# Earlier key roots, page gather and stores ahead of the loop, late rotations spread over eight tiles, and 19 unused products on TensorE

### What is the reference?

```python
w = weights[conditions]                        # one 32 x 32 matrix per sequence
x = x + einsum('bct,bcd->bdt', x, w)           # layer 0
q, k, v = x @ Wq, x @ Wk, x @ Wv               # 8 heads of q, 4 of k and v, 32 wide
q, k = rope(rms(q)), rope(rms(k))              # pos = kv_len + token
blk = block_tables[pos // 16]; off = pos % 16
k_blocks[blk, :, off, :] = k                   # new rows are written into the paged cache
v_blocks[blk, :, off, :] = v
k_all, v_all = k_blocks[block_tables], v_blocks[block_tables]
scores = q . k_all / 16, window of the last 128 positions, causal
x = x + (softmax(scores) @ v_all) @ Wo
```

### Which lines change?

- ScalarE takes the roots of the first three key chunks earlier (`KEY_STEPS`), and one unused Sqrt stands behind the sines.
- VectorE makes Q's tables and looks up the pages ahead of the second key chunk, and handles the last two key chunks behind `lhs_set` instead of before it.
- GpSimd gathers the base pages of j=1 between the scatters of tiles 19 and 20 instead of behind them all.
- The merged pages are stored by ScalarE's queue, in three pairs among its squares of Q, instead of by SyncE's.
- VectorE rotates groups 3 and 4 of Q one merge pair earlier each.
- The late tiles of Q are rotated one in each of the first eight tiles of the loop instead of two in each of the first four; so the loop proper begins at tile 8 instead of tile 4.
- TensorE multiplies the identity with 512 columns of constants 19 times, into PSUM bank 7, which nothing reads from them: 4 when seven groups of Q are done, 6 when K's first pages are in, 1 when half of them is turned, and 3, 3, 1, 1 behind the scores of stages 0 to 3.

```diff
--- before.py
+++ after.py
@@ -148,6 +148,7 @@
         match, miss = cut(SLOTS), cut(SLOTS)
         ss, sd = cut(HD), cut(HD)
         row_of, row_shifted, lost, rep_row, bits = cut(WR * BLOCK), cut(WR * BLOCK), cut(WR * BLOCK), cut(WR), cut(4)
+        ACT_ONE = cut(1)
         covered = cut(WR * BLOCK)
         assert used[0] <= 608
         n_cols = [0]
@@ -271,10 +272,11 @@
 
         KEY_CHUNKS = ((0, 4), (4, 12), (12, 20), (20, 28), (28, NT))
         KC = len(KEY_CHUNKS)
-        KEY_STEPS = ((5, 12), (13, 16), (21, 24), (29, 31), (None, None))
+        KEY_STEPS = ((5, 7), (13, 15), (21, 23), (29, 31), (None, None))
 
         QC, QN = 8, NT // 8
         Q_ORDER = (0, 1, 2, 6, 3, 7, 4, 5)
+        MERGED_AT = (5, 6, 7)
         Q_LATE = (6, 7)
         Q_AT = [Q_ORDER.index(n) for n in range(QC)]
         Q_TILES = [QN * n + k for n in Q_ORDER for k in range(QN)]
@@ -352,9 +354,6 @@
             sp.wait_ge(lhs_set, 1)
             for j in ORDER:
                 sp.dma_start(*read_back(j)).then_inc(rows_back[j], 16)
-            for i, (kv, j) in enumerate(LAYS):
-                sp.wait_ge(laid, i + 1)
-                sp.dma_start(upd[kv][P * j:P * (j + 1), :], BASE[j][kv]).then_inc((upd_k_stored, upd_v_stored)[kv][j], 16)
             out_tiles = out.rearrange("(j s) c t -> j (s c) t", s=TPS)
             with sp.Fori(0, NG) as g:
                 for b2 in range(2):
@@ -404,9 +403,10 @@
             pool.wait_ge(tables_q, 4)
             pool.wait_ge(matched, BACK)
             get_base(2)
-            put_rows(12, NT)
+            put_rows(12, 20)
             pool.wait_ge(l0_done, NT)
             get_base(1)
+            put_rows(20, NT)
 
             def gather_cache(g, buf, got, cache):
                 pool.indirect_dma_start(buf[g % 2], None, cache.rearrange("n g o d -> n (g o d)"),
@@ -648,14 +648,12 @@
             dve.tensor_copy(row_idx, PS[6][:, 128:128 + NT]).then_inc(row_set, 1)
             dve.wait_ge(tables_k, 4)
             rope_keys(0)
-            rope_keys(1)
             for part in table_parts(COS_Q, SIN_Q, 0):
                 dve.tensor_tensor(*part, ALU.mult).then_inc(tables_q, 1)
             pages_of(0, BACK)
+            rope_keys(1)
+            writers_of(0, 5)
             rope_keys(2)
-            writers_of(0, 5)
-            rope_keys(3)
-            rope_keys(4)
             writers_of(5, BACK)
             dve.wait_ge(dve_step, steps[0])
 
@@ -668,6 +666,8 @@
             link(dve.tensor_scalar(miss, match, 0.0, SKIP, ALU.is_equal, ALU.mult))
             link(dve.scalar_tensor_tensor(blk[:, 0:SLOTS], match, -1.0, miss, ALU.add, ALU.add))
             dve.tensor_tensor(lhs[1], blk.unsqueeze(1).to_broadcast([P, 8, PADDED]), place, ALU.mult).then_inc(lhs_set, 1)
+            rope_keys(3)
+            rope_keys(4)
 
             def turn_q(n, b2):
 
@@ -739,15 +739,15 @@
             rotate_q(1)
             rotate_q(2)
             only_sum_q(6)
+            rotate_q(3)
             for i in range(0, 2):
                 lay_back(i)
-            rotate_q(3)
+            only_sum_q(7)
             for i in range(2, 4):
                 lay_back(i)
-            only_sum_q(7)
+            rotate_q(4)
             for i in range(4, 6):
                 lay_back(i)
-            rotate_q(4)
             rotate_q(5)
             dve.tensor_copy(REPEAT.rearrange("p (r t) -> p r t", t=T),
                             c("eye_t").unsqueeze(1).to_broadcast([P, P // T, T])).then_inc(repeat_set, 1)
@@ -823,11 +823,10 @@
 
             for half in range(2):
                 turn(KG, KT, k_in, kt_set, 0, 0, half)
-            for n in range(4):
-                stage(n, n, 0)
-                for k in range(2 * n, 2 * n + 2):
-                    rotate_late(k)
-            with dve.Fori(1, NT // 4 - 1) as i:
+            for n in range(8):
+                stage(n, n % 4, n // 4)
+                rotate_late(n)
+            with dve.Fori(2, NT // 4 - 1) as i:
                 for m in range(4):
                     stage(4 * i + m, m, i)
             for n in range(NT - 4, NT + 3):
@@ -849,6 +848,7 @@
             act.wait_ge(angles, 1)
             act.activation(ANG[1], ANG[0], ACT.Sin).then_inc(sines, 1)
             act.activation(ANG[2], ANG[0], ACT.Sin, scale=0.5).then_inc(sines, 1)
+            act.activation(ACT_ONE, c("eps"), ACT.Sqrt)
 
             def keep_x1(j):
 
@@ -906,6 +906,13 @@
                 act.wait_ge(q_summed, n + 1)
                 act.activation(sd, ss, ACT.Sqrt, bias=c("eps"), scale=1.0 / HD).then_inc(q_root, 1)
 
+            def store_merged(k):
+
+                for i in range(2 * k, 2 * k + 2):
+                    kv, j = LAYS[i]
+                    act.wait_ge(laid, i + 1)
+                    act.dma_start(upd[kv][P * j:P * (j + 1), :], BASE[j][kv]).then_inc((upd_k_stored, upd_v_stored)[kv][j], 16)
+
             def square_q(i):
 
                 n = Q_ORDER[i]
@@ -923,6 +930,8 @@
                 if n >= 2:
                     act.wait_ge(q_rstd, n - 1)
                 square_q(n)
+                if n in MERGED_AT:
+                    store_merged(MERGED_AT.index(n))
             root_q(QC - 1)
 
 
@@ -1067,6 +1076,19 @@
                     spread_pages()
 
 
+            def stay_busy(count, bank):
+
+                for _ in range(count):
+                    pe.matmul(PS[bank][:, :], ident, CST[:, 0:512], start=True, stop=True)
+
+            pe.wait_ge(idx_set, 2)
+            pe.wait_ge(q_rstd, QC - 1)
+            stay_busy(4, 7)
+            pe.wait_ge(k_in[0], 32)
+            stay_busy(6, 7)
+            pe.wait_ge(kt_set, 1)
+            stay_busy(1, 7)
+
             def keys_of(buf, g, b2):
 
                 return buf[:, 512 * g + 256 * b2:512 * g + 256 * b2 + KEYS]
@@ -1149,6 +1171,8 @@
                     if m % 4 == 0:
                         pe.wait_ge(kt_set, n + 2)
                     score(j, m)
+                if not loop and j < 4:
+                    stay_busy((3, 3, 1, 1)[j], 7)
                 if loop or 3 <= j < NS + 2:
                     pe.wait_ge(p_kept, j - 2)
                 if loop or 1 <= j < NS + 1:
```

### What did one profiled run look like?

One profiled execution on the slowest core, in us unless ns is written; L12 is line 12 of the kernel. 1 busy time (PEld: TensorE's weight loads), 2 busy tenths in 40 slices (PEclk: granted clock), 3 DMA queues, 4 the chain that ended last, 5 costly groups with the idle time before them and its releaser, 6 DMA issues.

```text
span 415.1 us, 13060 instructions
## 1 busy us (share of the span) xinstructions
PE 347.0 (84%) x5032; PEld 264.7 (64%) x5032; DVE 346.4 (83%) x662; ACT 271.6 (65%) x869; POOL 215.3 (52%) x238
## 2 busy tenths in 40 slices
PE   0489899979431038999999999999999999999996
PEld 0268787758330015777777777777777777777774
DVE  5982489999299969989998998989989989899842
ACT  1247877635222215566787887888878878888782
POOL 5000288777703149347575766757757667575200
PEclk9999999989958555559899999999999999999999
DMA  5998653622999743222244342342333433432001
GB/s 179 226 432 303 213 183 123 242 80 85 361 422 396 295 143 117 73 73 84 82 121 136 109 119 96 101 149 93 110 123 96 128 115 96 131 116 83 28 25 39
DMA packets 28038, 63.61 MB, mean 153 GB/s; under 512 B 12875, under 2 KB 21995, under 8 KB 23184
## 3 DMA queue, kind: packets, MB, share of 16 engines
q0 software_dynamic: 11760, 33.16, 24.9%
q1 hardware_dynamic: 14144, 29.91, 20.3%
q10 hardware_dynamic: 2112, 0.26, 0.7%
HBM read 93.08 MB, written 21.50 MB: 276 GB/s over the span
## 4 chain that ended last, share of the span: by engine, by line
PE 60%; DVE 11%; DMA 11%; issue 8%; POOL 7%; ACT 2%; POOLq 0%; SPq 0%; DVEq 0%
PE bank L1121 16%; PE bank L1087 11%; PE bank L1131 8%; PE bank L1099 8%; PE bank L1108 7%; POOL new_rows L393 6%; PE bank L1079 4%; DMA updated_k<-arena 3%; PE bank L997 3%; DMA arena<-in_k_blocks,ints 3%; DMA arena<-new_rows 2%; DVE arena L761 2%; DVE arena L769 2%; PE bank L992 2%; DMA arena<-updated_k,ints 1%
## 5 line engine op out<-in xcount | busy, mean ns | idle before, releaser
L761 DVE STREAM_TRANSPOSE arena<-arena 128x1024 f32<-128x1024 f32 x64 | 121.3, 1898 | 2.7 <-DMA arena<-updated_k,ints 2.7
L937 ACT ACTIVATE arena<-bank,arena 128x176 f32<-128x176 f32 x256 | 100.0, 407 | 17.0 <-DVE arena L769 16.9
L769 DVE TENSOR_REDUCE arena<-bank 128x2 f32<-128x352 f32 x128 | 60.0, 509 | 23.9 <-PE bank L1087 23.8
L1121 PEld LDWEIGHTS bank<-arena 88*64 88x64 f32 x2048 | 67.7, 142 | 17.1 <-issue 11.2
L1121 PE MATMUL bank<-arena 88*64 88x32 f32 x2048 | 74.8, 228 | 2.8 <-ACT arena L937 2.0
L944 ACT ACTIVATE arena<-bank 88x512 f32<-88x512 f32 x128 | 69.0, 589 | 2.9 <-PE bank L1099 2.9
L950 ACT ACTIVATE arena<-bank 88x512 f32<-88x512 f32 x64 | 38.0, 594 | 40.8 <-PE bank L1108 40.7
L437 POOL TENSOR_SCALAR arena<-consts,small 128x176 f32<-128x176 f32 x32 | 28.6, 893 | 67.7 <-PE bank L1087 67.6
L393 POOL DMA_INDIRECT new_rows<-arena,ints x32 | 37.7, 1177 | 47.8 <-DVE arena L627 38.4
L1087 PE MATMUL bank<-arena 32*64 32x176 f32 x1024 | 57.2, 341 | 0.0
L937 ACT ACTIVATION_READ_ACCUMULATOR arena<-bank,arena 128x1 f32 x256 | 53.0, 207 | 0.0
(11 more groups left out here) (144 smaller groups left out, 524.3 us busy)
## 6 DMA issues: line engine op xcount, KB each, us to landing
arena<-new_rows SPq DMA_DIRECT2D x3, 2048.0 KB, 16.2
x_res<-in_x SPq DMA_DIRECT2D x4, 1024.0 KB, 17.3
out<-arena SPq DMA_DIRECT2D x32, 128.0 KB, 1.7
updated_k<-arena SPq DMA_DIRECT2D x3, 1024.0 KB, 9.3
updated_v<-arena SPq DMA_DIRECT2D x3, 1024.0 KB, 10.4
consts<-in_consts SPq DMA_DIRECT2D x1, 885.5 KB, 5.1
l_rows<-q_rows SPq DMA_DIRECT2D x1, 512.0 KB, 3.1
new_rows<-arena,ints POOLq DMA_INDIRECT x32, 2.8
```

Of the source, the lines that this page charges most:

```text
L761: dve.transpose(turned[p][:, cols].rearrange("p (g k o) -> p g o k", g=G // 2, o=BLOCK), buf[p][:, cols].rearrange("p (g o d) -> p g o d", ...
L769: ins = dve.tensor_reduce(NMAX[m][:, 2 * r:2 * r + 2], S_PS[2 * c_ + r][:, 0:2 * KEYS].rearrange("p (y k) -> p y k", k=KEYS), AX.X, ALU.min)
L937: ins = act.activation(PR[c_][:, u, :], S_PS[2 * c_ + r][:, KEYS * y:KEYS * (y + 1)], ACT.Exp, bias=NMAX[m][:, u:u + 1], scale=-1.0, accum ...
L1121: ins = pe.matmul(O_PS[c_][64 * x:64 * (x + 1), 64 * y + HD * r:64 * y + HD * (r + 1)], PT[m % 4][0:CH, at_:at_ + 64], VR[n2][0:CH, from_: ...
```

### How long did it take before?

| | |
|---|---|
| time, median of 3 runs | 416.73 us (416.40 to 417.08) |
| the profiled execution | 416.93 us, span 415.1 us |
| mean granted clock of TensorE | 0.913 |
| busy: PE, DVE, ACT, POOL | 347.0, 346.4, 271.6, 215.3 us |
| PE / DVE / ACT / POOL, share of the span | 84% / 83% / 65% / 52% |

### What happened to the run time?

Faster: a run takes 0.89% less time than it did.

| | before | after |
|---|---|---|
| time, median of 18 runs each | 416.18 us | 412.52 us |
| ratio, 95% interval | | 0.9911 (0.9891 to 0.9931) |
| profiled execution, its span | 416.93, 415.1 us | 410.87, 409.1 us |
| mean granted clock in it | 0.913 | 0.961 |

The kernel became faster by 0.9%, about 3.7 us; 10.5 us were forecast. Four of the 18 executions after, and none before, took 429.9 to 436.9 us at a mean clock of 0.896 to 0.915; the ratio leaves them out, and with them the mean of all 18 is 416.9 us after against 415.8 before. The two profiled executions lie 6.0 us apart, more than the medians, so differences read between the traces run a little large.

The account below looks back on a forecast made before the run. Up to 147 us a chain through GpSimd and the DMA engines was taken to set the time, and VectorE to limit the first tiles; -11 +4.5 -4 = -10.5 us gave 406 us, range 399 to 413.

Parts of the forecast that it names:

- the 11 us that I had counted on ahead of the loop: Ahead of the loop: VectorE turns the first K at 136 instead of 147.21, 11 us earlier.
- The second chunk's scatters: GpSimd's row scatters: with ScalarE's root five tiles earlier, the second chunk is ready about 6 us before 58.39.
- The gather of the base pages among the scatters: GpSimd's scatters: the gather gives back 3 us, so the rows land about 3.5 us earlier.
- The read-back, alone: Behind the scatters: the first read-back, no longer beside 2 MB, takes about 5 us instead of 9.22.
- Seven products behind K's arrival: TensorE before the first score: they cost about 8 us, partly hidden by turning; first score some 4.5 us late.
- The clock was to be high from there: TensorE from the first score on: high clock, where it had been 0.50 until a rise between 184 and 188.
- VectorE was to limit what that gives: First eight tiles: VectorE needs about 64 us where 16 stages took about 70.5; 4 of 6.5 us counted.
- The danger named: First score and first tiles: clock does not rise under the products, kernel slower at about 422 us; slower 0.08.
- the eleven products counted there: TensorE before the first score, clock not rising: eleven products at 1.7 us delay it by more than 10 us.

Follow-up runs that it names:

- the kernel with the moves undone: The kernel before with late rotations spread over eight tiles and the 19 products, none of the moves: 410.59, 413.32, 417.49 and 435.67 us; ratio 0.9884.

### Why the gain came, and why it was a third of the forecast

**The main cause of what was measured.** The kernel became 0.9% faster because three small gains add up, none of them the 11 us that I had counted on ahead of the loop: about 2.7 us net from a high clock in the first tiles, 1.2 us from the spread of the late rotations, and 2 us from an earlier K, together the 6.0 us between the profiled executions. In each of the loop's 64 stages VectorE first takes the minima of the scores, and the times of these minima divide one profiled execution of each kernel (us):

| | first K turned | first minimum | stages 0 to 16 | stages 16 to 24 | stage 24 to the end |
|---|---|---|---|---|---|
| kernel before | 147.21 | 152.88 | 70.4 | 30.2 | 161.6 |
| moves ahead of the loop alone | 145.93 | 151.61 | 69.7 | 30.2 | 161.7 |
| eight single late rotations alone | 146.20 | 151.88 | 70.9 | 27.9 | 161.6 |
| both, without the products | 145.30 | 150.97 | 70.4 | 28.9 | 161.5 |
| the whole change | 145.18 | 154.06 | 65.6 | 27.9 | 161.6 |

(1) The products lift the clock from 0.50 to 1.00 in the first tiles. Only with them do stages 0 to 16 take 65.6 us. From the first minimum to the end that is worth 5.8 us between the traces with and without them, and it costs 3.1 us ahead of the first minimum: 2.7 us net, about 1 us by the ratios of the times (0.9934 without them, 0.9911 with them, and the intervals overlap). (2) With one late rotation to a tile instead of two, stages 16 to 24 take 27.9 to 28.9 us instead of 30.2, with the products and without them: 1.2 us between the kernel before and the one with all but the products, and 1.0 more with them, which is part of the 5.8. (3) K's first pages are complete 2.0 us earlier in this pair of traces. Over four kernels with all the moves VectorE turned the first K between 144.91 and 145.93, over four with none of them between 146.13 and 147.21: 1.3 us between the means. With the gather of the base pages (`get_base(1)`) alone put back behind all scatters it was 147.22, and the ratio 0.9939 (0.9909 to 0.997) instead of 0.9911, with intervals that overlap.

By the times of whole executions less is shown. The moves with the single rotations, without the products, gave a ratio of 0.9934 (0.9901 to 0.9967). The moves alone gave 0.9964 and the single rotations alone 0.9974, each with an interval that touches 1; the single rotations with the products but without the moves gave 0.9884 (0.9783 to 0.9986), no worse than the whole change. So how the 0.9% divides among the three isn't shown by the times, only by the traces.

**Ahead of the loop 11 us were forecast, with the first K at 136. This is the step that failed: it was 2.0 us, at 145.18.** It failed in each of its parts:

- The second chunk's scatters were put about 6 us before 58.39, since ScalarE's root for the first keys moved up. The first of them ran at 55.93, 2.5 us earlier. I had followed the chain back to the root and moved the root. For the very first scatter the copy that fills `new_rows` then ended last, at 45.32; keys were being scaled from 39.14. The chain names only the wait that ended last, and here the next one ended only 3.6 us earlier (the first scatter had started at 48.89). The second chunk's keys were scaled at 53.90, only 0.7 us earlier than before (54.60), so GpSimd idled for 2.1 us until they were ready.
- The gather of the base pages among the scatters was to delay them by 3 us, so that the rows would land about 3.5 us earlier. It took 4.2 us, and the rows landed 2.2 us later, at 106.05.
- The read-back, alone, was put at about 5 us. It took 7.91. It is not alone: three read-backs of 2 MB are issued together and share the engines. At the 430 GB/s of that stretch 7.91 us is 3.4 MB.
- By these terms the merges could begin near 105 (103.81 less 3.5, and 5 for the read-back), and from there the first K was put at 136. Merging began at 114.05. And the sum followed the wrong resource. From 108 to 136 the DMA engines were busy at 0.92 to 1.05 of their time at 370 to 430 GB/s; read-backs, stores and cache gathers share them. When the last page of K was stored 4.65 us earlier, by another order on VectorE and by SyncE's queue, K's first pages came 1.0 us earlier, since K's gather from the cache, which took 10.73 us then and 6.9 us in the changed kernel, now ended last. The Trainium skill's page DMA: Bandwidth & Descriptors, section Issuing engines are not separate DMA queues, says that DMAs run on the same 16 engines whoever issues them and interleave. The traces agree: stores by ScalarE's queue had a median of 8.8 us to landing for K and 9.0 for V, stores by SyncE's, in the kernel before, 9.3 and 10.4, for 1 MB each.

**Seven products behind K's arrival were to cost about 8 us and make the first score some 4.5 us late: right.** They took 7.78 us, and from K's arrival to the first score it is 8.0 us instead of 4.2, so 3.8 us late. A product of 512 f32 columns took 0.92 us at full clock (three of them in 2.77), against an estimate of 0.85.

**The clock was to be high from there: right**, 0.97 in the 4 us from 148 and 1.00 on to 196, where it had been 0.50 up to 184. The Trainium skill's page TensorE: Matmul & The Clock Gate, section What's actually happening, says that the throttled state is the default and activity releases it; the trace agrees here, with 0.50 while TensorE waited for K and 1.00 under the products. It does not explain the kernel before, where TensorE was busy without a gap from 168 to 184 at 0.50.

**VectorE was to limit what that gives, at about 64 us for the first eight tiles, of which 4 us of gain were counted: right as far as it went, but it stopped too early.** The first 16 stages took 65.6 us instead of 70.4, a gain of 4.8, and VectorE was busy 3.96 to 4.00 of 4 us from 160 on. What the sum left out is the next eight stages: the tiles behind the last late rotation gained 2.3 us more (27.9 instead of 30.2), and as the table shows, that comes with the single rotations and not with the clock. Why, no run here shows. By stage 24 the lead was 5.9 us and it stayed. From the first score to the end the traces differ by 7.8 us, not 4.

**The danger named was a clock that does not rise under the products, with about 422 us: the right danger in the wrong place.** (Its own terms, -11, more than 10 and 13, add up to about 429; and four of the eleven products counted there ran from 130.84 on, while TensorE waited for K anyway.) The clock rises in every kernel with the products. It can fall again. With the products alone on the kernel before, two late rotations in a row held VectorE for 3.6 us, TensorE stood idle for 1.41 us, and the clock went to 0.50 for some 25 us; the shortest execution took 420.04 us, where 14 of 15 without the products took 414.45 to 419.1. With the single rotations added, two of four executions took 410.59 and 413.32 us. I had treated the products and the rotations as separate terms of one sum. The single rotations don't rule the fall out either: it came in kernels that have them, behind idle times of 1.24 and 1.23 us at 206.63 and 203.76.

With the measured parts the sum is -2.0 +3.8 -7.8 = -6.0 us, which is the difference of the two profiled spans; the medians differ by 3.7 us, since the profiled execution after was among the fastest of its kernel and that of before was slightly above its median. Part of this is luck: of the 11 us ahead of the loop 9 were missing, and the traces miss the sum by 4.5 us only because the loop gave 3.8 us more than was counted, 2.3 of them from stages that the sum had at nothing.

### What carries over to other kernels?

When the last wait of a chain is taken away, ask for each engine on it what it would have waited for next and when that ended, before the lead is carried on to the end; and where the DMA engines are saturated, count bytes in the stretch, not the hours of its starts. Unused products can bring a clock up, but it can be lost again at an idle time of a microsecond or so: even out the bursts on the engine that feeds TensorE as well, and don't count the two as separate gains. A store that is moved to another engine's program inherits every wait that stands ahead of it there.

### What did the hardware show that I had not expected?

- The granted clock fell after short idle times of TensorE in the loop: 1.41 us (0.79, then 0.50), 1.05 us (0.92, then 0.50), 1.24 us (0.97, then 0.50) and 1.23 us (0.63, then 0.50) in four kernels, while 0.92 us before 197.44 in the changed kernel was followed by one dip to 0.64 and back. The length of the idle time alone doesn't decide it: 1.02 us before 217.38, with the single rotations alone, was followed by no dip at all.
- It did not come back soon under the loop's products: TensorE was busy 20.00 of 20 us from 236 to 256 in the kernel with the moves undone, and the clock was 0.50 all the time. In the kernel before it came back under the same products between 184 and 188, and from 204 on it stayed at 1.00. Under the unused products, of 128 rows and 512 columns, it was up within the 7.78 us of the first fourteen instructions behind K.
- Whether it comes back soon, and whether it falls at all, differs between executions of one kernel: 410.59 and 435.67 us for the same program. Why, no run here shows.
